# Mixture-of-experts stages of a two-layer vision transformer: two slots for y and for the row numbers, row tables in tile order, scatters issued behind later gathers

## The edit

`y`, `idx` and `y_rows` get two slots each, taken by turns. POOL leaves the loop over experts for one loop over pairs of tiles: gather 2h, scatter 2h-3, gather 2h+1, scatter 2h-2. A scatter still waits for the one before it to land. VectorE waits with `y` of tile T until POOL has reached scatter T-1, at which point scatter T-2 has landed. The copy of a tile's row numbers moves from POOL to ScalarE, two tiles ahead. VectorE reads weight and row number straight from the tables, so `slot_row` and `slot_w` go. For that the tables stand in tile order, without gaps: routing writes them expert by expert, each at a start that VectorE loads into a register, and adds spare columns that point at dummy rows.

```diff
@@ -662,6 +662,7 @@
         starts = sb("starts", [1, first + TE + 1])
         slot_id = sb("slot_id", [128, TE, TT])
         empty = sb("empty", [128, TE, TT])
+        weight = sb("weight", [128, TE, TT])
 
         psX = [ctx.enter_context(nc.psum_tensor(f"r{layer}_psX{b}", [128, DC, 128], F32)) for b in range(XB)]
         psL = ctx.enter_context(nc.psum_tensor(f"r{layer}_psL", [128, TT, TE], F32))
@@ -690,8 +691,8 @@
             sp.dma_start(acc_rows, x_rows).then_inc(S("acc_out"), 16)
             sp.wait_ge(S("acc_out"), 16)
             if first:
-                sp.dma_start(plan.index[:, 0, :], io["all_index"]).then_inc(S("shared_in"), 16)
-                sp.dma_start(plan.weight[:, 0, :], io["valid"]).then_inc(S("shared_in"), 16)
+                sp.dma_start(plan.index[:, 0:TT], io["all_index"]).then_inc(S("shared_in"), 16)
+                sp.dma_start(plan.weight[:, 0:TT], io["valid"]).then_inc(S("shared_in"), 16)
                 sp.wait_ge(S("shared_in"), 32)
 
         @block.tensor
@@ -862,19 +863,27 @@
             for e in range(TE):
                 then(nc.vector.tensor_tensor(starts[:, first + e + 1:first + e + 2], starts[:, first + e:first + e + 1], tiles[:, e:e + 1], ALU.add))
 
+            last = slice(first + TE, first + TE + 1)
             then(nc.vector.tensor_scalar(plan.bounds[:], starts[:], -float(MIN_TILES), None, ALU.add))
+            then(nc.vector.tensor_scalar(plan.turns[:], plan.bounds[:, last], MIN_TILES, None, ALU.add))
+            then(nc.vector.tensor_scalar(plan.turns[:], plan.turns[:], 1, None, ALU.arith_shift_right))
             dve.wait_ge(S("placed"), TE * TT)
             for g in range(2):
                 half = slice(4 * g, 4 * g + 4)
                 then(nc.vector.tensor_copy(slot_id[:, half], psT[g][:, :, 1]))
                 then(nc.vector.scalar_tensor_tensor(slot_id[:, half], psT[g][:, :, 0], 128.0, slot_id[:, half], ALU.mult, ALU.add))
-                out = plan.weight[:, first + 4 * g:first + 4 * g + 4]
+                out = weight[:, half]
                 then(nc.vector.tensor_copy(out, psT[g][:, :, 2]))
                 then(nc.vector.tensor_tensor(out, psT[g][:, :, 3], out, ALU.add))
 
             then(nc.vector.tensor_scalar(empty[:], slot_id[:], 0.0, None, ALU.is_equal))
             then(nc.vector.scalar_tensor_tensor(slot_id[:], empty[:], dummy_row[:, 0:1], slot_id[:], ALU.mult, ALU.add))
-            then(nc.vector.tensor_scalar(plan.index[:, first:], slot_id[:], -1.0, None, ALU.add))
+            for e in range(TE):
+                at = TT if first and e == 0 else 0 if e == 0 else plan.start(dve, first + e)
+                then(nc.vector.tensor_scalar(plan.index[:, bass.ds(at, TT)], slot_id[:, e], -1.0, None, ALU.add))
+                then(nc.vector.tensor_copy(plan.weight[:, bass.ds(at, TT)], weight[:, e]))
+            at = plan.start(dve, first + TE)
+            then(nc.vector.tensor_scalar(plan.index[:, bass.ds(at, 4)], dummy_row[:].broadcast_to([128, 4]), -1.0, None, ALU.add))
 
 
 MIN_TILES = 3
@@ -882,16 +891,23 @@
 
 class Plan:
 
+    SPARE = TOK_TILES + 4
 
     def __init__(self, nc, ctx, layer, first):
         self.first = first
         self.experts = first + TE
-        self.index = ctx.enter_context(nc.sbuf_tensor(f"plan{layer}_index", [128, self.experts, TOK_TILES], I32))
-        self.weight = ctx.enter_context(nc.sbuf_tensor(f"plan{layer}_weight", [128, self.experts, TOK_TILES], F32))
+        self.most = self.experts * TOK_TILES
+        self.index = ctx.enter_context(nc.sbuf_tensor(f"plan{layer}_index", [128, self.most + self.SPARE], I32))
+        self.weight = ctx.enter_context(nc.sbuf_tensor(f"plan{layer}_weight", [128, self.most + self.SPARE], F32))
         self.bounds = ctx.enter_context(nc.sbuf_tensor(f"plan{layer}_bounds", [1, self.experts + 1], I32))
+        self.turns = ctx.enter_context(nc.sbuf_tensor(f"plan{layer}_turns", [1, 1], I32))
 
         width = 3 * 2 * 512 if layer == 0 else 2 * 1024 + 8 * D
         self.w_stage = ctx.enter_context(nc.sbuf_tensor(f"plan{layer}_w_stage", [128, width], F32))
+
+    def start(self, eng, n):
+
+        return eng.value_load(self.bounds[0:1, bass.ds(n, 1)], min_val=0, max_val=self.most - MIN_TILES) + MIN_TILES
 
 
 def build_experts(nc, io, res, x_rows, acc_rows, plan, layer, later=None):
@@ -909,7 +925,6 @@
     W = UP * (2 if gated else 1) + HC * D
     PARTS = HC // 2
     NB = 2 if gated else 4
-    LAG = 3 if gated else 2
     with ExitStack() as ctx:
         def sb(name, shape, dt=F32):
             return ctx.enter_context(nc.sbuf_tensor(f"e{layer}_" + name, shape, dt))
@@ -924,12 +939,10 @@
         gate = sb("gate", [128, HC, 128])
         hidden = sb("hidden", [128, HC, 128])
         hid_hl = sb("hid_hl", [128, 2, HC, 128], F16)
-        y = sb("y", [128, D])
+        y = sb("y", [128, 2 * D])
         y_sum = sb("y_sum", [128, D])
-        slot_w = sb("slot_w", [128, 1])
-        idx = sb("idx", [128, 1], I32)
-        slot_row = sb("slot_row", [128, 1], I32)
-        y_rows = sb("y_rows", [128, 1], I32)
+        idx = sb("idx", [128, 2], I32)
+        y_rows = sb("y_rows", [128, 2], I32)
         if not gated:
             b1 = sb("b1", [128, 2, HC])
             b2 = sb("b2", [128, 2, D])
@@ -945,9 +958,17 @@
             at = W - HC * D + m * D
             return w_hl[:, b, a, at:at + D]
 
-        def tiles_before(eng, n):
-
-            return eng.value_load(plan.bounds[0:1, bass.ds(n, 1)], min_val=0, max_val=NE * TOK_TILES - MIN_TILES) + MIN_TILES
+        tiles_before = plan.start
+
+        def ring(T, n):
+
+            return bass.ds((T % 2) * n, n)
+
+        def column(T):
+
+            if not isinstance(T, int):
+                T = nc.s_assert_within(T, 0, NE * TOK_TILES + 3, skip_runtime_bounds_check_because="an expert has at most TOK_TILES tiles")
+            return bass.ds(T, 1)
 
         def over_experts(eng, tile, finish):
 
@@ -970,13 +991,6 @@
             if finish:
                 finish(last, (NE - 1) % 2)
 
-        def column(T, n, lo):
-
-            if isinstance(T, int):
-                return T
-            return nc.s_assert_within(n * TOK_TILES + T - lo, 0, NE * TOK_TILES - 1,
-                                      skip_runtime_bounds_check_because="an expert has at most TOK_TILES tiles")
-
         SPLIT = 2 * PARTS
         piece = lambda k: slice(k * W // SPLIT, (k + 1) * W // SPLIT)
         block = ctx.enter_context(nc.Block())
@@ -996,7 +1010,7 @@
                     sp.dma_start(w_stage[:, piece(k)], io[f"experts{layer}"][bass.ds(n, 1), :, piece(k)].rearrange("a p w -> (a p) w")).then_inc(S(f"w_in{k}"), 16)
                 if not gated and not (isinstance(n, int) and n < 2):
                     lo = tiles_before(sp, n - 1)
-                    sp.wait_ge(S("y"), lo + LAG - 1)
+                    sp.wait_ge(S("y"), lo)
                     sp.dma_start(b1[:, b], io["b1"][bass.ds(n, 1)].rearrange("a p c -> (a p) c")).then_inc(S(f"b_in{b}"), 16)
                     sp.dma_start(b2[:, b], io["b2"][bass.ds(n, 1)].rearrange("a o d -> (a o) d").broadcast_to([128, D])).then_inc(S(f"b_in{b}"), 16)
 
@@ -1071,10 +1085,18 @@
                     wait(act, S("second"), lo)
                 nc.scalar.activation(w_hl[:, 1 - b, 0, piece(k)], w_stage[:, piece(k)], ACT.Copy, scale=WS).then_inc(S("w_high"), 1)
 
+            def next_rows(T):
+
+                nc.scalar.copy(idx[:, ring(T, 1)], plan.index[:, column(T)]).then_inc(S("idx"), 1)
+
+            for T in range(2):
+                next_rows(T)
+
             def turned(T):
                 act.wait_ge(S("turned"), T + 1)
                 wait(act, S("first"), T * PARTS)
                 nc.scalar.activation(xt_hl[:, 0], psX[:], ACT.Copy).then_inc(S("xt_high"), 1)
+                next_rows(T + 2)
 
             def tile(T, n, lo, b, b_prev, phase):
                 start = isinstance(T, int) and T == 0
@@ -1120,38 +1142,43 @@
         @block.gpsimd
         def _(pool):
 
-            nc.gpsimd.iota(y_rows[:], [[0, 1]], base=TOKENS, channel_multiplier=1).then_inc(S("y_set"), 1)
-            nc.gpsimd.memset(y[:], 0.0).then_inc(S("y_set"), 1)
-            pool.wait_ge(S("y_set"), 2)
-            pool.sem_inc(S("y"), LAG - 1)
-
-            def scatter(T):
-
-                wait_alone(pool, S, "scattered", T * 16)
-                wait_alone(pool, S, "y", T)
-                nc.gpsimd.indirect_dma_start(out=acc_rows, out_offset=bass.IndirectOffsetOnAxis(ap=y_rows[:, 0:1], axis=0), in_=y[:],
-                                             in_offset=None, compute_op=ALU.add).then_inc(S("scattered"), 16)
-
-            def tile(T, n, lo, b, b_prev, phase):
-                col = column(T, n, lo)
-                wait(pool, S("turned"), T)
-                nc.gpsimd.tensor_copy(idx[:], plan.index[:].rearrange("p n c -> p (n c)")[:, bass.ds(col, 1)]).then_inc(S("idx"), 1)
+            def gather(T, q):
+
                 wait_alone(pool, S, "idx", T + 1)
```

(85 more changed lines are left out.)

## The computation

```python
def _layernorm(x): ...                      # mean 0, variance 1, no scale

# layer 0: h is [64 images, 37 tokens, 256]; 1 shared expert, 8 routed, 2 taken per token
def _L0_ffn_ref(x, Wg_s, Wu_s, Wd_s, Wg, Wu, Wd, Wr, rb):
    def _expert(x, Wg, Wu, Wd):             # hidden width 512
        return jax.nn.silu(x @ Wg.T) * (x @ Wu.T) @ Wd.T
    shared = _expert(x, Wg_s, Wu_s, Wd_s)
    probs = jax.nn.sigmoid(jnp.einsum('bsh,eh->bse', x, Wr) + rb)
    scores, idx = jax.lax.top_k(probs, 2)
    cw = (jax.nn.one_hot(idx, 8) * scores[..., None]).sum(-2)
    out = shared
    for e in range(8):
        out = out + cw[..., e:e + 1] * _expert(x, Wg[e], Wu[e], Wd[e])
    return out

# layer 1: 8 experts, 2 taken per token, hidden width 1024
def _L1_ffn_ref(x, W1, b1, W2, b2, Wr, br):
    logits = x.reshape(-1, 256) @ Wr + br
    thresh = lax.top_k(logits, 2)[0][:, 1:2]
    weights = jax.nn.softmax(jnp.where(logits >= thresh, logits, -jnp.inf), axis=-1)
    h = jax.nn.gelu(jnp.einsum('td,edh->eth', xf, W1) + b1[:, None, :], approximate=False)
    expert_out = jnp.einsum('eth,ehd->etd', h, W2) + b2[:, None, :]
    return jnp.einsum('etd,te->td', expert_out, weights)

h = _L0_tok_ref(x, ...)                     # patches to 256 features
h = _layernorm(h + _L0_attn_ref(h, ...))
h = _layernorm(h + _L0_ffn_ref(h, ...))
h = _layernorm(h + _L1_attn_ref(h, ...))
h = _layernorm(h + _L1_ffn_ref(h, ...))
```

## Baseline

| what | before |
|---|---|
| times of three executions | 1475.03, 1480.33, 1481.74 us |
| median | 1480.33 us |
| span of the profiled execution | 1481.5 us, mean granted TensorE clock 0.810 |
| busy, PE / DVE / ACT / POOL | 1058.7 / 931.2 / 721.0 / 672.1 us |
| experts 0, first transpose to last | 386.1 to 789.7 us: 403.6 us, PE busy 295.8 |
| experts 1, first transpose to last | 1136.3 to 1444.0 us: 307.7 us, PE busy 250.5 |
| gathers, DMA_INDIRECT e_x | x104, 1054 ns each on POOL |
| scatters, DMA_INDIRECT sum | x109, 1670 ns each on POOL |

### Its profile

The page is one execution under the profiler, slowest core; times in us unless marked ns, Lnnn a source line. Parts: engine busy times, 40 slices in busy tenths (PEclk is TensorE's granted clock), DMA queues, the critical chain, the costliest instruction groups (busy, mean ns, idle before and its releaser), DMA issues. The chain is left out here.

```text
span 1481.5 us, 48639 instructions
## 1 busy us (share of the span) xinstructions
PE 1058.7 (71%) x16920; PEld 928.0 (63%) x16921; DVE 931.2 (63%) x3187; ACT 721.0 (49%) x2035; POOL 672.1 (45%) x978
## 2 busy tenths in 40 slices
PE   4888888755577776777774688888565787888880
PEld 3777776645466666666663577777455676777780
DVE  4988888839544444444453677777486565655763
ACT  3766667636322332333331566666355564554541
POOL 5877777606344444444443233333153343333442
PEclk9998899855699999999997555555555899989995
DMA  3011111040332332334421000000233543332224
GB/s 104 27 35 34 38 33 32 18 163 25 102 55 46 64 86 57 81 62 101 131 44 29 18 22 24 21 21 20 76 132 86 134 113 84 94 88 43 40 43 139
DMA packets 62748, 94.93 MB, mean 64 GB/s; under 512 B 10526, under 2 KB 47232, under 8 KB 62016
## 3 DMA queue, kind: packets, MB, share of 16 engines
q1 hardware_dynamic: 41872, 65.55, 14.1%
q0 software_dynamic: 20784, 28.19, 11.3%
HBM read 72.15 MB, written 26.94 MB: 67 GB/s over the span
## 5 line engine op out<-in xcount | busy, mean ns | idle before, releaser
L1051 PE MATMUL e_psH<-e_xt_hl,e_w_hl 128*128 128x128 f16 x4992 | 314.2, 223 | 38.5 <-DVE e_xt_hl L1189 30.4
L1051 PEld LDWEIGHTS e_psH<-e_xt_hl,e_w_hl 128*128 128x128 f16 x4992 | 297.5, 100 | 55.7 <-DVE e_hidden L1223 38.1
L1132 POOL DMA_INDIRECT sum<-e_y,e_y_rows x109 | 182.0, 1670 | 325.1 <-DVE e_y_rows L1185 307.3
L1022 PE MATMUL e_psY<-e_w_hl,e_hid_hl 128*128 128x256 f16 x1740 | 232.8, 288 | 7.0 <-DVE e_hid_hl L1200 6.5
L1022 PEld LDWEIGHTS e_psY<-e_w_hl,e_hid_hl 128*128 128x128 f16 x1740 | 176.7, 103 | 36.5 <-DVE e_hid_hl L1200 10.8
L1032 PE MATMUL e_psX<-routing_eye,e_x 128*128 128x128 f32 x212 | 48.3, 311 | 152.9 <-DMA e_x<-x,e_idx 152.9
L1077 ACT ACTIVATE e_xt_hl<-e_psX 128x256 f16<-128x256 f32 x106 | 40.7, 384 | 225.9 <-PE e_psX L1032 225.9
L1140 POOL DMA_INDIRECT e_x<-x,e_idx x104 | 109.6, 1054 | 87.6 <-POOL e_idx L1138 85.9
L1200 DVE TENSOR_TENSOR e_hid_hl<-e_hidden,e_hid_hl 128x256 f16<-128x256 f32 x290 | 117.3, 422 | 42.5 <-ACT e_hid_hl L1092 38.1
L1107 ACT ACTIVATE e_hidden<-e_psH,e_b 128x128 f32<-128x128 f32 x328 | 101.9, 363 | 80.5 <-PE e_psH L1051 79.3
L1174 DVE TENSOR_SCALAR e_y<-e_psY,e_slot_w 128x256 f32<-128x256 f32 x63 | 30.5, 484 | 165.2 <-DMA sum<-e_y,e_y_rows 163.8
(11 more groups left out here) (269 smaller groups left out, 2534.3 us busy)
## 6 DMA issues: line engine op xcount, KB each, us to landing
plan_w_stage<-experts SPq DMA_DIRECT2D x56, 256.0 KB, 4.3
plan_w_stage<-experts SPq DMA_DIRECT2D x32, 384.0 KB
a_x_in<-patches SPq DMA_DIRECT2D x32, 216.0 KB, 5.0
sum<-x SPq DMA_DIRECT2D x2, 2496.0 KB
x<-a_h SPq DMA_DIRECT2D x128, 37.0 KB
r_x<-x SPq DMA_DIRECT2D x6, 640.0 KB, 5.9
a_x<-sum SPq DMA_DIRECT2D x64, 37.0 KB
plan_w_stage<-experts SPq DMA_DIRECT2D x1, 2048.0 KB
```

The costliest lines, as they stand in the source:

```text
L1022: ins = nc.tensor.matmul(psY[:], hid_hl[:, a, m], down_w(b, z, m), start=m == 0 and (a, z) == (0, 0), stop=m == HC - 1 and a == 1)
L1051: ins = nc.tensor.matmul(psH[k % NB][:, z, mm], up_w(b, a, z, c, 2 * k + mm), xt_hl[:, r, c], start=i == 0, stop=i == 3 * DC - 1)
L1132: nc.gpsimd.indirect_dma_start(out=acc_rows, out_offset=bass.IndirectOffsetOnAxis(ap=y_rows[:, 0:1], axis=0), in_=y[:], in_offset=None, co ...
```

## Measured

Faster: a run takes 8.5% less time than it did.

The kernel went from 1481.03 us (median) to 1352.24 us (1349.79 to 1353.54), a ratio of 0.9152 with an interval of 0.9121 to 0.9182: 129 us less, where 70 were forecast, and below the stated range of 1385 to 1445.

The account below looks back on a forecast made before the run. The prediction took POOL's program order in the expert stages as the limit, not an engine's work. Sum: 1480 - 87 (52 and 35 off the stages) + 14 (tables) + 4 (first row numbers) = 1411 us, range 1385 to 1445.

Parts of the forecast that it names:

- What bounded the stages: Expert stages: POOL's program order, not an engine's work, is the limit; TensorE waits for x 86.6 and 66.4 us.
- what can come back: TensorE's waits for x: about 73 and 51 us within reach; 52 us off experts 0, 35 off experts 1.
- The caution that the weight loads and splits would keep a part back: Near an expert's start, weight loads slow gathers and splits on ScalarE and VectorE hold TensorE; not all comes back.
- The inner tile: Experts 0: gather issued once the transposes before it are done; inner tiles fall from about 5.8 to about 4.6 us.
- What the change adds: Routing's table writes, 7 us for each layer; first row numbers behind ScalarE's first weight splits, about 2 us each.
- 17 and 19 small operations: Routing: tables written by 17 and 19 small operations instead of one; with register loads estimated at 7 us each layer.
- The way to the other side: Register loads, indexed operands cost several us each, gathers collide with scatters, x waits near 120 us: about 1500 us; slower 0.03.

## Afterwards

### Why the forecast had the direction right and took off too little

The change took 129 us off (1481.0 to 1352.2 us); the forecast was 70 us, to 1411 us, with 1385 as its lower end. The main cause is one ring in experts 0 that the single slot of `y` closed, which the change shortened and cut, and POOL's order in experts 1, which asked for `y` too early. With these, experts 0 fell from 403.6 to 312.4 us and experts 1 from 307.6 to 246.9 us.

**What bounded the stages: right in experts 0, half right in experts 1.** The forecast said that GpSimd's (POOL's) program order, not an engine's work, was the limit: with one slot of `y`, VectorE holds `y` until the last scatter has landed, POOL waits for that `y`, and the next gather stands behind. With one slot alone put back into the changed kernel, experts 0 grew from 312.4 to 371.8 us and VectorE waited 169.8 us for POOL's signal that the slot was free. In experts 1 the slot was not the reason: in the kernel before, VectorE waited 0.6 us there for a scatter to land, while POOL waited 134.7 us for a `y` that was not ready.

**The step that failed: what can come back.** The forecast counted only TensorE's waits for gathered rows as within reach, 73 us in experts 0 and 51 in experts 1, and took 52 and 35 off the stages. Those waits alone fell by 48.3 and 51.3 us. But the tile loops fell by 91.2 and 60.7 us, and two terms were missing:

- TensorE's waits for VectorE in experts 0. VectorE works in order, so while it stood before `y`, the low halves, the weight splits and the low half of the next x stood too. All of TensorE's waits but those for x fell from 34.1 to 7.4 us there, -26.7 (before, the low half of x 28.3, the hidden rows 3.3, their low half 1.5, and 1.0 with no releaser; after, 2.0 and 5.4). In experts 1 they grew from 5.9 to 13.5 us, +7.6; why was not tested.
- TensorE's busy time. The same matmuls kept it busy for 16.7 us less in experts 0 and 17.3 us less in experts 1. A part of this is the clock: behind a wait of 5.2 us, 18 matmuls took 3.86 us in place of 2.13, and the mean granted clock rose from 0.96 to 0.98 and from 0.93 to 0.98. The rest is more overlap between matmuls of different lines; the two were not separated.

In experts 0 that is -48.3 - 26.7 - 16.7 = -91.7 of the 91.2 measured, in experts 1 -51.3 + 7.6 - 17.3 = -61.0 of 60.7. With one slot alone put back, all three terms of experts 0 came back: the waits for x by about 24 us, the other waits from 7.4 to 29.9 us, the busy time from 279.1 to 291.8 us. The caution that the weight loads and splits would keep a part back held in experts 0 only, where 25.1 us of waiting for x are left; in experts 1 all 51.3 us came back, not 35.

**The inner tile: the number right, the way to it in part luck.** The forecast had about 4.6 us for an inner tile of experts 0, since a gather could go out as soon as the transposes before it are done; it is 4.52 us. But the gather goes out 1.24 us behind them, in POOL's order behind a scatter that waits 1.64 us for its predecessor to land. TensorE's other products are just long enough to cover this.

**What in the change did it.** In experts 0 it is one ring: scatter, landing, `y`, row numbers, scatter. With one slot of `y` the tile cannot be shorter than that ring, which was 5.9 us before (scatters at 567.49 and 573.39), while transposes come 4.52 us apart once it is cut. The shortening was not seen in the forecast at all: the new code copies the row numbers that release the scatter right behind `y`, where they had stood behind 0.75 us of low halves. Three kernels between before and after divide the 91.2 us of experts 0 into steps, each measured beside the ones above it:

| experts 0 | us | step |
|---|---|---|
| the kernel before | 403.6 | |
| row numbers for the scatter copied right behind `y` | 366.2 | -37.4 |
| with new tables, direct reads, POOL's loop over pairs | 373.1 | +6.9 |
| with two slots of `y` | 326.7 | -46.4 |
| with the gather's row numbers copied on ScalarE (the kernel after) | 312.4 | -14.3 |

The reordering alone, in the kernel before, took the whole to 1444.5 us. The size of a step depends on what stands beside it: the second slot is worth 59.4 us where ScalarE copies the gather's row numbers, and that copy's move is worth nothing where `y` has one slot (371.8 and 373.1 us).

In experts 1 it is the order on POOL. Scattering three tiles back instead of two, alone in the kernel before, took experts 1 from 307.6 to 269.0 us and the whole to 1441.2 us; the old order put back alone into the changed kernel took experts 1 from 246.9 to 291.9 us. The second slot is worth 9.1 us there. How the other 13 us (269.0 to 256.0) divide between the moved copy, the direct reads of the tables and POOL's loop was not measured.

**What the change adds: right in kind, 7 us too small.** The forecast had 18 us for both stage starts, 14 for writing the tables and 4 for the first row numbers; it is 11.5 and 13.5, 25.0 us. With the row-number copy alone back on POOL the two starts were 9.4 and 8.8 us longer than before, which is the price of the tables. The other 2.2 and 4.7 us are the first row numbers, which stand behind ScalarE's weight splits. The forecast spoke of 17 and 19 small operations; the tables took 17 in either layer. Ahead of all but the first expert's two writes there is a gap of about 0.77 us, in which a start is loaded into a register. With the copy back on POOL the kernel took 1353.6 us, not told apart from 1352.2: the shorter starts give back 6.9 of the 14.3 us that experts 0 loses, and the remainder is not clear in the medians. Behind the last transposes of experts 0 two scatters follow where before there were three, and the next stage starts 4.8 us sooner; the forecast had left this out.

**The way to the other side** (register loads of several us, and gathers that collide with scatters so that the waits for x stay) did not come about: a load and what stands around it took 0.77 us, and the wait for x fell to 25.1 us in experts 0.

### What to carry to other kernels

Where an engine waits in program order for a transfer to land, count not only the wait that the slowest engine shows for its next input, but everything that stands behind the waiting instruction, and the lower clock that can follow. Write down the ring that one buffer slot closes, with the duration of each link, and compare it with the work of a tile. While the ring is the limit, a link taken out of it comes back nearly in full: moving a 0.14 us copy took 0.67 us out of the ring and 37.4 us off 63 tiles, 0.6 us each. A second slot is of little help where the issuing engine stands before data that are not made yet; there the order has to change. And when the ring is cut, look at what the engine still does in order: here most gathers of experts 0 still stand behind a scatter that waits for a landing.

### What the runs showed of the hardware that was not expected

- With VectorE waiting for it at once, an accumulating scatter of 128 rows of 1 KB held its slot for 3.8 us from its start on POOL to the next write of `y` (433.16 to 436.97, in the kernel with the row numbers right behind `y`), of which 1.6 are POOL's own; near weight loads it was 6.8 us in the kernel before (558.61 to 565.45).
- In the kernel before, 5.2 us of waiting on TensorE cost another 1.7 us in the matmuls behind: 18 of them took 3.86 us at a mean granted clock of 0.54 instead of 2.13 us at 1.00 (1160.72 and 1243.36 in the timeline). A wait of 1.92 us (ahead of 1243.08) cost nothing of the kind.
- A load of one number from a table in SBUF into a register of VectorE took 0.30 us by itself, and the gap that it left between VectorE's instructions was 0.76 to 0.81 us (routing 1 of the kernel after).
